# ScalarE issues its window loads at the head of a step instead of its end

### What does this kernel compute?

```python
edge_index = jnp.stack([src, dst])
# mlp: per edge relu([x[src], x[dst], attr32] @ W1 + b1) @ W2 + b2, summed by destination
x = _layernorm(x + _L0_gnn_ref(x, edge_attr_32, src, dst, W1, b1, W2, b2))
# gatv2, 4 heads: g = leaky_relu(xl[src] + xr[dst] + attr16 @ W_e); softmax of att.g by destination,
# weighted sum of xl[src], batch norm, gelu
x = _layernorm(x + _L1_gnn_ref(x, edge_index, edge_attr_16, ...))
# gat, 1 head: e = leaky_relu(s_src[src] + s_tgt[dst]); softmax by destination, weighted sum of h[src], elu
x = _layernorm(x + _L2_gnn_ref(x, edge_index, W, a))
# mean of x[src] by destination
x = _layernorm(x + _L3_gnn_ref(x, src, dst))
```

### What does the change do?

ScalarE's three window loads for batch i+2, with the wait and the register loads that go with them, move from the last place in `step(i)` to the first. SyncE's four stay where they are. The amount of work, the tiles and the number of slots stay the same.

```diff
             def step(i):
+                w = i + 2
+                if L.window and w.exists():
+                    wait(act, z_made, w.used(Q))
+                    load_windows(nc, act, L, S, win, win_in, w, range(SP_TILES, B))
                 if soft and (i + (-2)).exists():
                     exponentiate(i + (-2))
                 if L.window and i.exists():
@@
                     copy_cols(i.n)
                 if isinstance(i.n, int) and i.n >= turns_at:
                     copy_tails(i.n)
-                w = i + 2
-                if L.window and w.exists():
-                    wait(act, z_made, w.used(Q))
-                    load_windows(nc, act, L, S, win, win_in, w, range(SP_TILES, B))
 
             over_batches(-2, step, act, start)
```

### What does the profiler show before the change?

One profiled execution on the slowest core, in us unless ns is written; L12 is line 12 of the kernel. 1 busy time (PEld: TensorE's weight loads), 2 busy tenths in 40 slices (PEclk: granted clock), 3 DMA queues, 4 the chain that ended last, 5 costly groups with the idle time before them and its releaser, 6 DMA issues. The chain is left out here.

```text
span 7087.7 us, 134156 instructions
## 1 busy us (share of the span) xinstructions
PE 5546.2 (78%) x36891; PEld 4914.7 (69%) x36891; DVE 4762.8 (67%) x7961; ACT 1455.9 (21%) x4343; POOL 4955.5 (70%) x5209
## 2 busy tenths in 40 slices
PE   5778878888876788778788773588888888887299
PEld 4666767777765666666666653588888888887299
DVE  4446777777755888888788864566666666665455
ACT  1112222222212222222222221222222222221201
POOL 5766777777775777777777776377777777776444
PEclk6556666555555555555555555555555555555599
DMA  6655666666653555555555552555555555554397
GB/s 156 159 130 153 171 160 161 157 159 159 160 143 92 150 146 147 144 147 147 145 144 147 146 134 64 61 111 112 110 109 110 111 110 109 111 109 83 97 360 294
DMA packets 1384868, 995.18 MB, mean 140 GB/s; under 512 B 927343, under 2 KB 1293041, under 8 KB 1375058
## 3 DMA queue, kind: packets, MB, share of 16 engines
q1 hardware_dynamic: 906402, 750.00, 36.1%
q0 software_dynamic: 165856, 169.99, 14.8%
q10 hardware_dynamic: 312400, 72.71, 5.0%
HBM read 676.85 MB, written 315.92 MB: 140 GB/s over the span
## 5 line engine op out<-in xcount | busy, mean ns | idle before, releaser
L465 POOL DMA_INDIRECT gat_G<-gat_src,src_cols x1612 | 1528.9, 948 | 611.2 <-issue 487.5
L465 POOL DMA_INDIRECT mlp_G<-mlp_src,src_cols x1612 | 1533.4, 951 | 563.6 <-issue 482.0
L465 POOL DMA_INDIRECT gatv_G<-gatv_src,src_cols x1612 | 1528.7, 948 | 542.4 <-issue 488.4
L802 PE MATMUL gat_z<-gat_win,gat_hot 128*128 128x1 f32 x3234 | 720.8, 352 | 298.0 <-DVE gat_msg L549 182.8
L802 PEld LDWEIGHTS gat_z<-gat_win,gat_hot 128*128 128x128 f32 x3234 | 707.2, 330 | 342.4 <-issue 309.1
L798 PE MATMUL gatv_z<-attr_w,gatv_attrT 112*128 112x448 f32 x462 | 425.1, 1024 | 434.0 <-DVE gatv_msg L549 391.5
L838 PE MATMUL gat_sums<-gat_msg,gat_same 128*128 128x65 f32 x3234 | 713.9, 410 | 1.2 <-issue 1.2
L838 PEld LDWEIGHTS gat_sums<-gat_msg,gat_same 128*128 128x128 f32 x3234 | 708.3, 330 | 1.4 <-issue 1.4
L838 PE MATMUL gatv_sums<-gatv_msg,gatv_same 128*128 128x68 f32 x3234 | 690.9, 403 | 1.3 <-issue 1.3
L838 PEld LDWEIGHTS gatv_sums<-gatv_msg,gatv_same 128*128 128x128 f32 x3234 | 688.4, 321 | 1.5 <-issue 1.4
L838 PE MATMUL mlp_sums<-mlp_act_out,mlp_same 128*128 128x64 f32 x3234 | 633.2, 375 | 0.0
(11 more groups left out here) (494 smaller groups left out, 10560.4 us busy)
## 6 DMA issues: line engine op xcount, KB each, us to landing
mean_block<-blocks SPq DMA_DIRECT2D x74, 1568.0 KB, 9.9
sums_gatv<-gatv_out_rows SPq DMA_DIRECT2D x231, 252.0 KB
sums_gat<-gat_out_rows SPq DMA_DIRECT2D x231, 231.0 KB
blocks<-gat_build_area SPq DMA_DIRECT2D x216, 245.0 KB
mlp_rel<-rel_rows SPq DMA_DIRECT2D x231, 224.0 KB
sums_mlp<-mlp_out_rows SPq DMA_DIRECT2D x231, 224.0 KB
gatv_rel<-rel_rows SPq DMA_DIRECT2D x231, 224.0 KB
gat_rel<-rel_rows SPq DMA_DIRECT2D x231, 224.0 KB
```

Source lines behind the costliest of these rows:

```text
L465: pool.indirect_dma_start(out=G[:, b.gq, j * L.gathered:(j + 1) * L.gathered], out_offset=None, in_=L.gather_table, in_offset=bass.Indirec ...
L802: last = pe.matmul(z[b.q % 2][:, j * w:(j + 1) * w], hot[:, b.q, j, :], win[:, b.q, j, part * w:(part + 1) * w], start=not ax and part == ...
```

### How fast was the old version?

| | |
|---|---|
| median of three | 7094.78 us |
| profiled execution, its time | 7089.44 us |
| its span in the profile | 7087.7 us |
| busy: TensorE, weight loads | 5546.2 us, 4914.7 us |
| busy: VectorE, ScalarE, GpSimd | 4762.8, 1455.9, 4955.5 us |
| mean granted TensorE clock | 0.561 |
| GpSimd gathers of a pass (gat) | 1612, 948 ns each, 1528.9 us busy, 487.5 us of "issue" between |
| GpSimd waits for z, whole run: mlp, gatv, gat | 40.0, 20.6, 30.4 us |
| TensorE's z waits for a window DMA, whole run: mlp, gatv, gat | 21.8, 38.0, 58.6 us |

### Faster or slower?

Run time went down by 0.6%.

The changed kernel takes 7053.11 us (median; 7045.23 to 7056.2), against 7095.84 us before (7084.85 to 7100.25) in the same comparison: ratio 0.994, 95% interval 0.9929 to 0.9951. It is faster by 42.7 us. The forecast was faster by 75 us, and 7053 us lies above its range. The profiled execution took 7049.3 us, its span is 7047.6 us.

The account below looks back on a forecast made before the run. GpSimd's gathers set the pace, about 8.7 us per batch of seven; its waits for z, 33.3 + 20.3 + 23.2 = 76.8 us, would nearly all go: 7094.8 - 75 = about 7020 us, 7004 to 7048 in 8 of 10 cases.

Parts of the forecast that it names:

- this term: Mlp pass, steps with column copies: GpSimd's waits for z, 33.3 us, counted as gained by loading a batch earlier.
- about 11 us on the step: Mlp pass: steps of 15 us fall to about 11, still above GpSimd's 8.7, its lead covering a few.
- The next term: Ends of the gatv and gat passes: GpSimd's waits for z, 20.3 and 23.2 us, counted as nearly all gained.
- The failed step of the prediction: Gat tail: without the 4.3 us wait for a window, the 11.8 us step falls to 7.5, under GpSimd's 8.7.
- puts nothing new ahead of ScalarE's other work: ScalarE's order: loads at the head of step i+1 stand where those ending step i stood, for one batch later.
- The rival that TensorE's own matmuls set the tail steps: Softmax tails, a rival from the follow-up runs: TensorE's own work sets step length, so 7053 us and unchanged waits; no chance given.
- figure of 7.5 us of TensorE work a step: Gat tail: step length from one z to the next without the window wait, 7.5 us, under GpSimd's 8.7.
- The way to the other side: DMA engines: earlier loads collide with gathers, each of 1612 x 3 a few ns later, giving 7110 us; slower 0.02.

### Why was the prediction wrong in size, and where?

**The main cause of the measured gain: in the mlp pass TensorE's next z no longer needs the windows that ScalarE loads behind its copies of column groups.** (z stands for the matmuls that spread the destination rows over the edges of a batch; a window is the block of destination rows that they read. The column groups are extra results of TensorE in the first 56 steps of this pass, which ScalarE copies at the end of a step.) With the change in the mlp pass alone the kernel took 7061.75 us against 7094.16 before, 32.4 of the 42.7 us. In ScalarE's order the loads still stand right behind its waits for TensorE: in the changed kernel it waited until 480.52 for a column group, copied it and issued its loads at 481.39. But they are for a batch later, and z had started at 480.42 without them. Before, TensorE stood idle for about 4 us ahead of z in such a step, 63.8 us in 19 waits between 300 and 700 us. The trace names no releaser for them; that they were for the windows shows in that none of them is left now. Of two steps in which TensorE's sums took the same 3.23 us, the one before took 15.24 us from z to z (503.34 to 518.58) and the one now takes 11.21 (469.21 to 480.42). GpSimd, which may start gathers only so many batches ahead of z, lost 33.3 us in the steps with column copies (between 300 and 700 us) and loses 0.9 us now. The prediction put 33.3 us on this term and about 11 us on the step, and both were right.

**The next term was wrong: GpSimd's waits for z at the ends of the gatv and gat passes, 20.3 and 23.2 us, were counted in full.** In the changed kernel they are 21.0 and 17.3 us. These are the tail steps, from step 217 of a pass, in which TensorE also turns (transposes) the last sums and ScalarE copies them. The failed step of the prediction is that without the 4.3 us for which z waited for a window, the gat tail step of 11.8 us falls to 7.5 us, under the 8.7 us that GpSimd needs for a batch. It fell to 11.0 us. It subtracted a wait that the trace gives to a window DMA, as if nothing else held z. A second releaser, VectorE's weighing (the gathered rows times their softmax weights), came just before the window. In the kernel before it shows in the timeline of the gat tail, at the same z that waited 4.29 us:

```profile
6492.17 0.18 ACT L715 ACTIVATE gat_out_rows<-gat_z 128x7 f32<-128x7 f32 x1 [1.27 <-issue]
...
6492.55 0.62 DVE L549 TENSOR_TENSOR gat_msg<-gat_G,gat_z 128x448 f32<-128x448 f32 x1 [5.96 <-ACT gat_z L719]
```

The weighing ends at 6493.17 (6492.55 + 0.62) and z starts at 6494.09. So at most 0.92 us of the 4.29 could be had from an earlier window. In the changed kernel z starts 0.15 us behind the end of the weighing (6458.02 + 0.62, then 6458.79), so 0.77 us was had. In the other steps of that tail it is alike: the distance was 0.66 to 1.02 us and is 0.14 or 0.15 us, and a step with a copy of the same size became 0.55 to 0.85 us shorter. Over the whole pass the gathers of gat became 6.3 us shorter. In the gatv tail the same distance was 0.33 to 0.51 us and is 0.26 in nearly every step. Six steps there became 1.2 us shorter together, but GpSimd's first wait for z was 1.0 us longer in this trace, and the gathers took 2036.8 us before and 2037.1 after.

In the gat tail, from the start of one z to that of the next, in us, for the second four of its eight copies, by their size:

| columns copied | 512 | 384 | 320 | 240 |
|---|---|---|---|---|
| kernel before | 11.98 | 11.78 | 11.54 | 11.42 |
| changed kernel | 11.43 | 10.98 | 10.89 | 10.87 |
| changed, softmax passes with the loads behind the exponentials | 9.70 | 9.25 | 9.03 | 8.76 |
| kernel before with the loads ahead of the copies | 9.69 | 9.25 | 9.03 | 8.75 |

**Why the weighing is late: ScalarE works in order.** At the end of a tail step ScalarE waits for TensorE's turns, which are the last thing in TensorE's step, copies them, issues three loads, and only then does the exponentials that the weighing needs. That the change puts nothing new ahead of ScalarE's other work, as the prediction said, was true and was the trap: the loads had stood between the copy and the exponentials before, and the change left them there. Three runs show it. With the loads of the softmax passes behind the exponentials the kernel took 7024.18 us, 28.9 less than the changed one, and the waits for z fell to 5.2 us in gatv and 9.1 in gat. With the tail copies behind the exponentials, one step later, it took 7004.28 us, the waits for z in gatv were gone and 6.4 us were left in gat. The kernel before with its loads moved ahead of the copies of columns and tails took 7020.18 us.

The Trainium skill, on the page DMA: Bandwidth & Descriptors, section Issuing engines are not separate DMA queues, says that the time a sequencer needs to initiate a DMA is usually small relative to the DMA itself. Here this time is what counted: ScalarE shows 12.4 us of "issue" ahead of its exponentials in 8 steps of the gat tail, 1.55 us a step, and with the loads behind the exponentials the gap ahead of them is gone. Nor was it small beside the transfer: in the step of the kernel before that is shown above the three issues took 1.35 us, and z could start 3.39 us after the first of them began.

**The rival that TensorE's own matmuls set the tail steps falls.** With those matmuls unchanged and the tail copies alone moved in ScalarE's order, 48.8 us were saved against the changed kernel. The prediction's figure of 7.5 us of TensorE work a step, under GpSimd's 8.7, is borne out: in that run two z started 7.82 us apart (6412.45 and 6420.27), and six steps took 8.7 us each on the average. It just had not been the wait for windows alone that kept the step from it.

**The way to the other side did not come.** The prediction feared 7110 us, if the earlier loads collided with the gathers. No such cost shows on GpSimd: a gather keeps it busy for 949 ns in gat after the change and 948 before, 948 in gatv both times, and its idle time between gathers that waits for nothing is 487.5 us in gat both times. When each gather landed was not read.

**A batch more of lead is one way; not waiting is the other.** The change leaves the loads behind ScalarE's waits for TensorE and gains by loading for a batch later. The kernel before with its loads ahead of the copies gains by issuing them before the wait. In the gat tail the windows of ScalarE were issued 3.4 us ahead of the z that reads them in the kernel before, 13.8 us in the changed kernel and 10.0 us in that run: in both, z waits for the weighing and no more for windows. That run beats the change by 32.9 us, because it also takes the loads from ahead of the exponentials, which the change doesn't.

**The rest of the gain, about 10 us, lies in the softmax passes.** The gathers of gat became 6.3 us shorter, and GpSimd's waits at the ends of the passes for ScalarE's copies of the carried rows (the results of the tail) fell from 23.7 to 21.5 us in gatv and from 19.8 to 16.8 in gat. With the change in the mlp pass alone both are back at 23.7 and 19.8, and the gathers of gat take 2046.5 us again. No run had the change in the softmax passes alone, so these figures rest on one trace of each kernel.

The Trainium skill, on the page Perfetto Trace Analysis, section DMA Instruction — HWDGE (DVE, Sync), says that the profiler's window of a DMA instruction leaves the movement of the data out. The traces agree: in the gat tail of the kernel before the issues began at 6490.70 and took 1.35 us, and z could start only at 6494.09. Whoever asks what a load holds up has to look at the waits, not at the issue's length.

### What carries over to other kernels?

A wait is put down to the releaser that came last; before its length is counted as a gain, look up in the timeline when each of the other semaphores of the same instruction was satisfied, and count only the distance to the second last. When a piece of work moves from the end of a loop step to the head of the next, nothing has moved in the engine's own order; only the batch that it is for has changed. On an engine that works in order, put the work of the chain first, then the issues, and last whatever waits for another engine: that order gave 74.0 us here, with each load still in its own step.

### What did the runs show that was not expected?

Moving ScalarE's small tail copies by one step gave more than all waits for z in the two softmax tails had been (48.8 us against 21.0 + 17.3): the copies of the carried rows moved with them, for which GpSimd waited 21.5 us in gatv and 16.8 in gat, and then 12.5 and 11.9. Three window loads with their register reads cost ScalarE about 1.5 us in which it computes nothing, more than the copy and the two exponentials behind them together (0.18, 0.21 and 0.18 us in the gat tail).
